# A changed passage from attention to the first expert tiles, an earlier norm beside their last tiles, and a four-column high part in the window attention

### Which function is being tuned?

```python
# layer 0, splat attention: products with gauss (T x 64) and its transpose
attn = jnp.einsum('bis,bjs->bij', gauss, gauss)
attn = attn / (jnp.sum(attn, axis=-1, keepdims=True) + EPS)
# layer 0, block: softmax attention, residual, norm, routed experts
x = x + _msa(_layernorm(x, ln1_w, ln1_b), w_qkv, w_proj)
x = x + _moe_mlp(_layernorm(x, ln2_w, ln2_b), gate_w, gate_b, w1, w2)
# layer 1, window attention: 16 x 16 key pairs per token and head, softmax over 256
A = jnp.einsum('bshd,bsjhd,bskhd->bshjk', Q, K_win, Kp_win) / jnp.sqrt(jnp.float32(D))
P = jax.nn.softmax(A.reshape(b, s, H, W1 * W2), axis=-1).reshape(b, s, H, W1, W2)
Z = jnp.einsum('bshjk,bsjhd,bskhd->bshd', P, V_win, Vp_win)
```

### Which lines change?

Five edits. (1) `hi_of_low`, a per-head value times a column, is computed for four columns and broadcast in the next instruction, not for 4 x 32 equal copies. (2) The turns of attention results (`turn_y`) are made in eight batches of two tiles, each in a pair of PSUM banks, with one reciprocal and one multiplication for both tiles. (3) This work begins four steps ahead of the last half instead of two, and tiles 8 to 11 of batch 1 (two batches), their turned quotients and the routing counts of batch 0 are placed in the last two steps of the attention loop; only tiles 12 to 15 are turned after it. (4) After the loop, the turns of `gauss` and the first 4 of 16 pairs of splat sums are placed between the steps of batch 1's norm and gate, and ScalarE takes them in that order; VectorE interleaves likewise. (5) Beside the expert tiles, the results of batch 0 are added in steps 18 and 20 and their statistics taken in steps 19 and 21; GpSimd forms the scales after tile 20 instead of 21, VectorE normalises in step 22, and TensorE waits for the last tile's results ahead of `setup_product`.

```diff
-RESULTS_AT = 19
+RESULTS_AT = 18
...
-YT_BANK, PROJ_BANK, MSA_BANK, GATE_BANK, COUNT_BANK = (6, 4, 6, 7), (5, 6, 2, 3), (4, 6, 7, 1), (5, 6), (4, 7)
+Y_BATCH = ((0, 2, 4), (2, 4, 4), (4, 6, 4), (6, 8, 4), (8, 10, 4), (10, 12, 4), (12, 14, 0), (14, 16, 2))
+YT_BANK, PROJ_BANK, MSA_BANK, GATE_BANK, COUNT_BANK = (6, 4, 4, 7), (5, 6, 5, 4), (4, 5, 0, 1), (6, 2), (6, 3)
+GAUSS_BANK, SUM_BANK = 7, (5, 7)
+FIRST_BATCH = (HALVES - 1) * MT - 4
...
-    hi_of_low = sb("block_max_hi_of_low_rows", [P, 2, HG, WIN], BF16)
+    hi_of_low = sb("block_max_hi_of_low_rows", [P, 2, HG], BF16)
...
-                if n == MTILES - 3:
+                if n == MTILES - 4:
...
-        take_y(GROUPS * QH - 1)
-
-        for c in range(QH, NCH):
...
+        take_yT(2)
+        take_y(GROUPS * QH - 1)
+
+        take_msaT(2)
+        take_yT(3)
+        act.activation(warm[:], eps[:], ACT.Sqrt)
+        take_gauss(0)
+        take_msaT(3)
+        take_gauss(1)
         second_half_norm(tmp_tok, moe_tok)
...
-        def turn_y(lo, hi):
-
+        def turn_y(i):
+
+            lo, hi, bank = Y_BATCH[i]
+            if lo < MT:
+                pe.wait_ge(sem("y_taken"), NG * QH)
+                pe.wait_ge(sem("ring_taken"), turn_place(HALVES - 1))
+                pe.wait_ge(sem("quotients"), i)
+            elif bank == MX:
+                pe.wait_ge(sem("y_taken"), GROUPS * QH - 1)
+                pe.wait_ge(sem("msaT_ready"), QH)
+                pe.wait_ge(sem("quotients"), i)
+            else:
+                pe.wait_ge(sem("y_taken"), GROUPS * QH)
+                pe.wait_ge(sem("scores_taken"), GROUPS * STEPS * 2)
             for t in range(lo, hi):
-                if t == 2:
-                    pe.wait_ge(sem("gate_sums_ready"), 2)
-                if t == 0:
-                    pe.wait_ge(sem("y_taken"), NG * QH)
-                back = 3 if t < MT else 4
-                if t % MT >= back:
-                    pe.wait_ge(sem("quotients"), t - back + 1)
                 for g in range(NG):
-                    m = pe.transpose(ps[:, y_bank(t), g * P:(g + 1) * P], Yraw[g][:, t * P:(t + 1) * P], ident[:])
-                m.then_inc(sem("y_tok_in_psum"), 1)
+                    m = pe.transpose(ps[:, bank + t - lo, g * P:(g + 1) * P], Yraw[g][:, t * P:(t + 1) * P], ident[:])
+            m.then_inc(sem("y_tok_in_psum"), 1)
 
         def turn_quotients(c):
 
-            pe.wait_ge(sem("quotients"), max(4 * c + 4, MT if c else 6))
+            pe.wait_ge(sem("quotients"), y_batches(4 * c + 4))
+            if c == 0:
+                pe.wait_ge(sem("gate_sums_ready"), 2)
             for t in range(4 * c, 4 * c + 4):
                 m = pe.transpose(ps[:, YT_BANK[c], (t % 4) * P:(t % 4 + 1) * P], tmp_tok[:, t, :], ident[:])
             m.then_inc(sem("yT_in_psum"), 1)
...
+                turn_y(2)
+            elif k == 3:
+                turn_y(3)
+                turn_quotients(0)
+            elif k == 4:
+                turn_quotients(1)
             elif k in (5, 6):
                 project_y(k - 5)
             elif k == 7:
@@ -1431,6 +1457,12 @@
                 gate(0)
             elif k == 9:
                 gate(1)
+            elif k == 10:
+                turn_y(4)
+            elif k == 11:
+                turn_y(5)
+                route_counts("m0", COUNT_BANK[0], 0, MT)
+                turn_quotients(2)
 
         qk_product(EARLY + 1)
         qk_product(EARLY + 2)
...
-                first_batch(n - (HALVES - 1) * MT + 2)
-
-
-        pe.wait_ge(sem("y_taken"), GROUPS * QH)
-        pe.wait_ge(sem("scores_taken"), GROUPS * STEPS * 2)
-        turn_y(MT, NT)
-        route_counts("m0", COUNT_BANK[0], 0, MT)
-        for c in range(QH, NCH):
-            turn_quotients(c)
-        for c in range(QH, NCH):
-            project_y(c)
+                first_batch(n - FIRST_BATCH)
...
+        project_y(2)
+        turn_y(6)
+        turn_y(7)
         turn_msa(2)
+        turn_quotients(3)
+        gate(2)
+        project_y(3)
+        turn_gauss(0)
         turn_msa(3)
-        gate(2)
+        turn_gauss(1)
         gate(3)
-
-        pe.wait_ge(sem("slots_ready"), 1)
...
+        splat_sums(0, 4)
         route_counts("m0", COUNT_BANK[1], MT, MT)
...
+        splat_sums(4, NT)
...
+        pe.wait_ge(sem("tile_ys_ready"), FIRST_TILE["m0"] + MTILES)
...
-        def quotients_of(b):
-
-            for t in range(b * MT, (b + 1) * MT):
-                dve.wait_ge(sem("y_tok_in_psum"), t + 1)
-                v = ps[:, y_bank(t), :].rearrange("p (h r) -> p h r", r=32)
-                chain(dve.reciprocal(rden[:, t % 2], v[:, :, DK:DK + 1]), st)
-                dve.tensor_tensor(tmp_tok[:, t, :].rearrange("p (h d) -> p h d", d=DK), v[:, :, 0:DK],
-                                  rden[:, t % 2].broadcast_to([P, H, DK]), ALU.mult).then_inc(sem("quotients"), 1)
-
...
+        def quotients_of(i):
+
+            lo, hi, bank = Y_BATCH[i]
+            n = hi - lo
+            dve.wait_ge(sem("y_tok_in_psum"), i + 1)
+            v = ps[:, bank:bank + n, :].rearrange("p t (h r) -> p t h r", r=32)
+            den = rden[:, i % 2, 0:n]
+            chain(dve.reciprocal(den, v[:, :, :, DK:DK + 1]), st)
+            dve.tensor_tensor(tmp_tok[:, lo:hi, :].rearrange("p t (h d) -> p t h d", d=DK), v[:, :, :, 0:DK],
+                              den.broadcast_to([P, n, H, DK]), ALU.mult).then_inc(sem("quotients"), 1)
+
+        def gate_row():
+
+            at = CH - 2 * E
+            dve.wait_ge(sem("gate_sums_in_psum"), 1)
+            dve.tensor_copy(gate_sums[:, 0:E], ps[:, 6, at:at + E])
...
@@ -1999,21 +2044,28 @@
             first_max(logits, "m0", lo, hi)
 
         quotients_of(0)
+        max_rows(HALVES - 1)
+        quotients_of(1)
+        quotients_of(2)
+        gate_row()
+        quotients_of(3)
         turned("yT_in_psum", YT_BANK, "yT_ready")
-        residuals(0)
-        ln_stats(moe_tok, lo=0, hi=MT, done="h2_var")
+        ln_stats(moe_tok, chunk=residual, lo=0, hi=MT, done="h2_var")
         turned("msaT_in_psum", MSA_BANK, "msaT_ready")
         dve.wait_ge(sem("h2_scale"), 1)
-        gate_logits(0)
         for t in range(MT):
             last = dve.tensor_scalar(tmp_tok[:, t, :], moe_tok[:, t, :], col[:, 0, t:t + 1], col[:, 3, t:t + 1],
                                      ALU.add, ALU.mult)
             if t % 4 == 3:
                 last.then_inc(sem("h2_ready"), 1)
-        quotients_of(1)
+        gate_logits(0)
+        quotients_of(4)
+        quotients_of(5)
         route_slots("m0", COUNT_BANK[0], MT)
-        residuals(1)
-        ln_stats(moe_tok, lo=MT, hi=NT)
+        residual(2)
+        quotients_of(6)
+        quotients_of(7)
+        ln_stats(moe_tok, chunk=lambda c: residual(c) if c > QH else None, lo=MT, hi=NT)
         dve.wait_ge(sem("ln_std"), B + 1)
         chain(dve.reciprocal(col[:, 3, MT:NT], col[:, 4, MT:NT]), st)
...
-            elif RESULTS_AT <= i < RESULTS_AT + QH:
-                add_results(i - RESULTS_AT)
-                if i == RESULTS_AT + QH - 1:
+            elif RESULTS_AT <= i < RESULTS_AT + 2 * QH:
+                c, by = divmod(i - RESULTS_AT, 2)
+                if by == 0:
+                    add_results(c)
+                else:
+                    results_stats(c)
+                if i == RESULTS_AT + 2 * QH - 1:
                     stats1(0)
-
-        tile_copies(TileCopies(dve, "m0", times_one, ln2_affine), FIRST_TILE["m0"], 0, "m0", beside=beside_m0)
+            elif i == RESULTS_AT + 2 * QH:
+                norms1(0)
...
+        tile_copies(TileCopies(dve, "m0", times_one, ln2_affine), FIRST_TILE["m0"], 0, "m0", beside=beside_m0)
...
-        norms1(0)
...
-            chain(dve.tensor_scalar(hi_of_low[:, two], spread_nM, low_part[:], None, ALU.mult), st)
-            dve.tensor_tensor(mparts[:, two], spread_nM, hi_of_low[:, two], ALU.subtract) \
+            chain(dve.tensor_scalar(hi_of_low[:, two], nM, low_part[:], None, ALU.mult), st)
+            dve.tensor_tensor(mparts[:, two], spread_nM,
+                              hi_of_low[:, two].unsqueeze(2).broadcast_to([P, HG, WIN]), ALU.subtract) \
                 .then_inc(sem("win_mparts"), 1)
...
```

More of the change, by code:

```diff
@@ L147, in ring_before, with y_batches @@
     return next((q for q in range(r - 1, -1, -1) if ring_bank(q) == ring_bank(r)), -1)
-def y_bank(t):
-    return MX + t % 3 if t < MT else t % 4
+def y_batches(tiles):
+    return sum(1 for lo, hi, bank in Y_BATCH if lo < tiles)
 def turn_place(X):
@@ L305, in build @@
     assert at <= gauss_at
-    rden = sb("rden", [P, 2, H, 1])
+    rden = sb("rden", [P, 2, 2, H, 1])
     route = sb("route", [P, 4, NT, E])
@@ L1031, in _, with take_yT, take_msaT, take_gauss @@
                     take_y(n // MT - 1)
-        take_y(GROUPS * QH - 1)
-        for c in range(QH, NCH):
+        def take_yT(c):
             act.wait_ge(sem("yT_in_psum"), c + 1)
```

(103 more changed lines are left out.)

### Where does the old version spend its time?

One profiled execution on the slowest core, in us unless ns is written; L12 is line 12 of the kernel. 1 busy time (PEld: TensorE's weight loads), 2 busy tenths in 40 slices (PEclk: granted clock), 3 DMA queues, 4 the chain that ended last, 5 costly groups with the idle time before them and its releaser, 6 DMA issues.

```text
span 988.7 us, 21855 instructions
## 1 busy us (share of the span) xinstructions
PE 899.5 (91%) x7985; PEld 451.9 (46%) x7985; DVE 809.3 (82%) x1733; ACT 616.8 (62%) x936; POOL 454.8 (46%) x722
## 2 busy tenths in 40 slices
PE   4879999999999999987987899999999999997983
PEld 2312222222222223477974455555555555553973
DVE  6588999999999997474735888899899998996576
ACT  7656777777777777631355566565666656564941
POOL 3033000100001002343541499997878778786594
PEclk9578999999999999976998999999999999998997
DMA  3334821020212000152227111100000000001113
GB/s 89 100 90 115 144 80 53 23 73 6 70 33 75 2 2 3 38 162 55 65 77 221 34 36 35 36 29 27 25 26 27 24 27 24 27 19 34 39 41 104
DMA packets 71148, 54.12 MB, mean 55 GB/s; under 512 B 8931, under 2 KB 65235, under 8 KB 71043
## 3 DMA queue, kind: packets, MB, share of 16 engines
q1 hardware_dynamic: 67971, 47.25, 17.7%
q0 software_dynamic: 3072, 5.48, 1.8%
HBM read 38.73 MB, written 13.69 MB: 53 GB/s over the span
## 4 chain that ended last, share of the span: by engine, by line
PE 67%; DVE 11%; POOL 10%; issue 6%; ACT 3%; DMA 1%; POOLq 1%; SPq 1%; DVEq 0%; ACTq 0%
PE ps L1320 13%; PE ps L1303 11%; PE ps L1685 9%; PE ps L1270 8%; PE ps L1648 8%; PE ps L1661 3%; PE ps L1636 3%; DVE mx_halves L1846 2%; PE ps L1669 2%; PE ps L1522 2%; PE ps L1532 2%; POOL arena L830 1%; DVE z_and_den L2218 1%; POOL arena L812 1%; DVE key_max L2181 1%
## 5 line engine op out<-in xcount | busy, mean ns | idle before, releaser
L1846 DVE TENSOR_REDUCE mx_halves<-ps 128x1 f32<-128x512 f32 x512 | 328.6, 686 | 24.1 <-PE ps L1270 20.7
L1027 ACT ACTIVATE arena<-ps 128x1024 f32<-128x1024 f32 x256 | 248.1, 1021 | 96.0 <-PE ps L1303 96.0
L2181 DVE TENSOR_REDUCE key_max<-ps 128x64 f32<-128x1024 f32 x128 | 156.5, 1224 | 26.1 <-PE ps L1648 18.6
L1320 PE MATMUL ps<-arena 128*32 128x512 f32 x1024 | 137.2, 608 | 0.0
L1153 ACT ACTIVATE arena<-ps 128x1024 f32<-128x1024 f32 x128 | 131.1, 1024 | 9.7 <-PE ps L1669 7.8
L1303 PE MATMUL ps<-arena 123*128 123x512 bf16 x512 | 135.3, 387 | 0.1
L1648 PE MATMUL ps<-arena 64*128 64x256 f32 x1024 | 132.0, 377 | 1.1 <-POOL arena L812 1.0
L1162 ACT ACTIVATE xnT_and_red<-ps 128x256 f32<-128x256 f32 x128 | 49.2, 384 | 130.5 <-DVE xnT_and_red L2210 130.5
L731 POOL CAST max_parts<-neg_max 128x16 bf16<-128x16 f32 x16 | 3.1, 193 | 268.5 <-DVE neg_max L1835 268.5
L1270 PE MATMUL ps<-arena 48*128 48x512 bf16 x512 | 103.0, 403 | 12.8 <-DVE mx_halves L1846 10.8
L1648 PEld LDWEIGHTS ps<-arena 64*128 64x128 f32 x1024 | 97.7, 187 | 10.2 <-ACT arena L1145 2.4
(11 more groups left out here) (322 smaller groups left out, 1323.9 us busy)
## 6 DMA issues: line engine op xcount, KB each, us to landing
arena<-v_padded SPq DMA_DIRECT2D x128, 64.0 KB
arena<-in_L_ffn_w SPq DMA_DIRECT2D x2, 2048.0 KB, 9.0
arena<-in_L_ffn_w SPq DMA_DIRECT2D x16, 256.0 KB, 6.7
m_tokens_sorted<-xnT_and_red SPq DMA_DIRECT2D x2, 1548.0 KB, 16.2
arena<-m_tokens_sorted SPq DMA_DIRECT2D x48, 64.5 KB, 1.9
arena<-q_parts SPq DMA_DIRECT2D x32, 96.0 KB
arena<-q_parts SPq DMA_DIRECT2D x80, 32.0 KB
arena<-k_parts SPq DMA_DIRECT2D x24, 96.0 KB
```

The costliest lines, as they stand in the source:

```text
L1027: act.activation(probs[:, k % 2, 2 * pair:2 * pair + 2, :], ps[:, 2 * pair:2 * pair + 2, :], ACT.Exp, scale=SCALE) \
L1320: mm = pe.matmul(ps[32 * h:32 * h + 32, YB, :], Vg[:, G % RING, m, h, :], probs[:, n % 2, h, :], start=m == 0, stop=m == MT - 1)
L1846: dve.tensor_reduce(mxh[:, X % 2, i % 2, i // 2:i // 2 + 1], ps[:, ring_bank(r), :], AX, ALU.max, negate=True).then_inc(sem("ring_taken"), 1)
L2181: dve.tensor_reduce(cmax[:, n % 2].rearrange("p (g s) -> p g s", s=TB), ps[:, t:t + 2, :].rearrange("p a (g s j) -> p (a g) s j", s=TB, j= ...
```

### How long did it take before?

| what | value |
|---|---|
| median of 3 runs | 988.48 us (986.4 to 992.54) |
| the profiled execution: its time, its span | 990.46 us, 988.7 us |
| TensorE (PE) busy | 899.5 us, 91% of the span |
| VectorE (DVE) busy | 809.3 us, 82% |
| ScalarE (ACT), GpSimd (POOL) busy | 616.8 us, 454.8 us |
| the passage, 424 to 432 us: PE busy, granted clock | 6.43 us of 8, 1.00 |
| the passage, 432 to 460 us: granted clock | 0.53 in its first 4 us, 0.50 in the rest |
| window attention, 650 to 850 us: PE, DVE, POOL busy in 50 us | 48.46, 45.2 to 45.3, 39.9 to 41.0 us |

### What happened to the run time?

Faster: a run takes 1.1% less time than it did.

The kernel after took 977.27 us (median of 3 runs, 976.98 to 977.79) beside 988.48 us: a ratio of 0.9889, 95% interval 0.9865 to 0.9912. The forecast was 977.5 us. The total hides that its parts came out differently.

What follows compares the result with a forecast made beforehand. No single engine was taken as the bound: the passage's chain hops between engines, TensorE bounds the window attention. 988.5 - 6 - 3 - 3 = 976.5 us, taken as 977.5 for overlapping gains; range 971.5 to 984.5.

Steps and rivals of the forecast that it cites:

- The window attention: Window attention: TensorE, busy 97%, waits for VectorE's chain once per divided chunk; twice 0.18 us off eight waits, about 3 us.
- shorter stalls at the eight divided chunks: Window attention: TensorE's waits of 1.4 us each shrink by twice 0.18 us in eight places, about 3 us.
- The four columns themselves: Window attention, VectorE: the four-column form should cost about 170 ns instead of 351, freeing some 23 us of VectorE.
- The passage: From the attention loop to the first expert tile: splat output and first tile come about 6 us earlier.
- statistics of batch 1: After the attention loop: these, and the routing behind them, come 3 us earlier as four tiles are left to turn.
- splat sums: Before the first expert tile: 7.09 us of sums lose about a quarter to the wait for counts; output 6 us earlier.
- The loop grew: Attention loop: the change moves about 2.6 us of TensorE work into it.
- The scatter: GpSimd, before the first expert tile: 3.3 us earlier lets that tile start about 450.5 instead of 456.72 us.
- The end of the expert tiles: Between the last expert tile and the turns for layer 1: about 2 us plus about 1 us, 3 us in all.
- the norm: End of the expert tiles: GpSimd's power, 1.68 us, and VectorE's normalisation leave the path to layer 1's turns, about 2 us.
- gaps: Late expert tiles: splitting sums from statistics takes about 1 us of TensorE gaps away.
- The rival named in the prediction: Extra turns stall the attention loop by 5 us, scatter no earlier, layer 1 setup waits anyway: 990 us; no separate chance given.

Runs made afterwards that it cites:

- The passage alone: The kernel before with edits 2 to 4 only (batches of two tiles, half a batch ahead, interleaved order after the attention loop): 985.71 us, ratio 0.9983.

### Why was the prediction right in its total and wrong in its terms?

**The main cause of the outcome.** Of the 11.2 us, about half is the four-column form: alone it took 0.9943 of the time of the kernel before (0.9924 to 0.9962), 5.6 us. It works through a loop that runs over two blocks and three engines: from VectorE's maxima over keys (key_max) over its small operations and its multiplication of sums by values (times_values) to ScalarE's copy of the sums and on to TensorE's value products, masks and scores. That loop took 5.34 us, TensorE's own work on two blocks 5.24. The form takes 222 ns instead of 351, and TensorE became the limit: blocks of 2.62 and 2.72 us in turn became 2.62 throughout, and the stage shrank from 352.3 to 346.8 us with this form alone, to 347.2 in the kernel after. The loop is shown by the kernel before with nothing changed but ScalarE's copy cut from 256 to 64 columns (384 to 224 ns), which leaves 192 columns of the softmax denominators out and so is of use as a probe only. It reached 2.62 us a block and 347.2 us too, with VectorE's work untouched.

**The window attention: the step that failed.** The prediction priced this part at 3 us, by shorter stalls at the eight divided chunks, 0.36 us each. The stalls got only 0.12 us shorter, from 1.4 to 1.3 us, as the saving of 0.13 us counts once in each and not twice; the pace between them gave the rest. With the short copy these stalls didn't get shorter at all (1.5 us at most), and the stage still got 5.1 us shorter. The error was to take TensorE for the limit because it was busy 97% there and the chain of waits named nothing but TensorE. The wait for the copy was booked as a longer run of value products, 0.96 us instead of 0.86 in every second block. The four columns themselves were put at 170 ns and took 222.

**The passage: the direction right, the terms and the last wait missed.** The prediction gave it 6 us net at the first tile, by statistics of batch 1 that come 3 us earlier and splat sums of which a quarter is done by then. From an event ahead of all changes to the first tile the trace gives 3.4 us; the first tile itself starts 6.8 us earlier, which looks like the forecast, but 3.4 of these are the start-up's scatter. The loop grew by 3.3 us instead of 2.6, since TensorE waited 0.69 us for the last quotients inside it; the statistics of batch 1 came 1.9 us earlier instead of 3 once the start-up's 3.4 us are taken off (431.56 before, 426.24 after). Behind the statistics another 1.5 us were gained, half of what was forecast. TensorE had the splat sums done at 435.89 us (443.98 before), 4.7 us earlier net, but VectorE came to copy them only at 436.76 us, behind the last operation of its routing:

```profile
436.76 0.34 DVE L2079 COPY arena<-ps 128x64 f32<-128x64 f32 x2
```

So the sums no longer decide when the splat products start; VectorE's routing does. The scatter was to be the other chain that holds the first tile: a start 3.3 us earlier was to give the full 6, a step for which the prediction has no reason. It started 2.0 us earlier (440.75 before, 435.37 after) and did not hold the tile. The load of the first sorted tokens began at 446.60 us and such loads took 1.9 us, while the tile's transpose waited until 449.88 us for the splat output on VectorE.

With tiles 8 to 11 put back behind the attention loop only 0.7 of the 3.4 us was left, so working on it during the last steps of attention is what pays here, more than joint quotients. The passage alone took 0.9983 of the time before (0.9965 to 1.0001); its trace lost 2.4 of its 3.5 us again ahead of the window attention, about 1 of them to TensorE's lower clock and the rest for a cause that stays open. The four traces that have the new end of the tiles lost nothing there.

**The end of the expert tiles: size missed.** The prediction gave 2 us for the norm and 1 us for gaps. Alone this part gave 1.1 us by its ratio (0.9989, 0.9973 to 1.0006) and 1.9 us in the trace, first tile to first key_max. Over all traces that stretch took 90.3 to 90.9 us with it and 91.7 to 95.1 without. The turns for layer 1 did start 1.8 us earlier, counted from the first tile. The 16 products behind them took 2.12 us instead of 3.78, at the 2.4 GHz level, but the kernel with the four-column form alone, with the old end, had 2.12 us too, so this is not shown to be the part's doing. And the next addition to x waits for a load that waits for GpSimd's last sends, and the norm's power (1.68 us on GpSimd) now stands ahead of three of them instead of two. The wait in the kernel after:

```profile
502.47 1.07 POOL L683 DMA_INDIRECT m_results<-arena  x1 [0.16 <-issue]
503.98 0.98 POOL L683 DMA_INDIRECT m_results<-arena  x1 [0.44 <-DVE arena L2124]
505.26 0.97 POOL L683 DMA_INDIRECT m_results<-arena  x1 [0.30 <-issue]
...
510.56 0.69 DVE L2142 TENSOR_TENSOR x_tok<-x_tok,tmp_tok 128x512 f32<-128x512 f32 x1 [2.19 <-DMA tmp_tok<-m_results]
```

VectorE waited 2.19 us for the load, which is where the earlier products went; with the old end and equally quick products it waited 1.29 us. That the power's place causes it is read from the order of these rows; it wasn't moved back alone.

**The sum.** Forecast 6 + 3 + 3, less 1 for overlap; traced 3.4, 1.8 and 5.1. Two terms too large and one too small met near the measured 977.27 us. That is luck, and the close total is no evidence for the terms. The rival named in the prediction, extra turns stalling the loop by 5 us and no earlier scatter, didn't occur: the loop lost 3.3 us and the scatter did move.

### What carries over to other kernels?

When one engine is busy 97% and still alternates between two periods, look for a loop through the other engines that spans several iterations, and compare its length with that engine's work over as many; any piece of the loop, on any engine, is then worth its time until the two are equal, and nothing beyond. Here 0.13 us off one piece and 0.16 us off another both gave the same 0.10 us in two blocks. Read a stage's steady pace from equal events one iteration apart, before pricing its rare stalls. An earlier result pays only as far as the next event that does not move with it, here a load behind GpSimd's sends and VectorE's routing behind which the splat sums waited. And before a quicker stretch is credited to an edit, look whether other traces with the old code have it as well.

### What did the hardware show that was not expected?

A VectorE multiplication of 128x128 FP32 values from SBUF to SBUF took 215 ns at best and 1935 ns at worst in the same kernel, beside GpSimd operations on SBUF; added to each of 128 blocks it cost 24 us; its own time was 53.8 us in all (421 ns in the mean). The VectorE operation on 128x4 values from PSUM took 222 ns beside 351 for 128x128: 32 times fewer values save 129 ns.

The same 16 products of TensorE, behind the same wait of 2.27 us and with the same code there, took 2.12 us in one trace and 3.70 to 3.99 us in three others; the granted clock there was 1.00 in the first and 0.50 to 0.55, the 1.2 GHz level, in the others. What decides between them was not found.
